# Two attention passes with the engines one step apart, and the node-id preparation moved into the relation pass

## What was changed

**One step apart.** In a soft pass TensorE now transposes the one-hots of `q+2` and fetches quad `q+1` in step `q`, one quad further ahead of VectorE than before. VectorE makes the one-hots of `q+3` first, then adds quad `q-9` (before: `q-8`, at the step's end), then weights `q-8`, scores `q` and does its linking piece. The loads of block numbers into registers stand at `k` = 3 (for the fetch) and at `k` = 0 behind the fetch (for the sum); VectorE's stand at `k` = 1. ScalarE copies for `q+2`. Each pass steps through 202 quads, not 204.

**Ids and links.** The work of stage (3) is split into 13 + 5 pieces plus the closing ones. TensorE's stand in the relation pass at every fourth quad from quad 4 on, in the eighth PSUM bank (`spare_bank`), VectorE's eight quads later; `links` is worked out at VectorE's quad 88, and the bias is added at quad 92. The ring of one-hots of that pass gets 7 quads for 12 (`REL_BUFS`), since the scan's buffers lie in its place. `links_set` is now waited for by GpSimd ahead of its memset of `acc`, in which the ids lie, and TensorE begins the sum pass of layer 0 when the last message is made (`quad_rdy`).

The diff, cut to its core (counts of semaphores and ScalarE's part are left out; the old step is in the listing above):

```diff
+REL_BUFS = 7
+SET_AT = 4
+END_AT = SET_AT + 4 * SETS + 4
+LATER = REL_BUFS + 1
...
+        rel_oh = arena[:, N_OH:N_OH + REL_BUFS * QUAD * P].rearrange("p (q j c) -> p q j c", j=QUAD, c=P)
+        spare_bank = banks[:, 7, :]
...
+                if n == 2:
+                    pool.wait_ge(links_set, 1)
+                else:
                     pool.wait_ge(acc_used, 1)
...
+                    if linking and k == 0:
+
+                        pe.wait_ge(quad_rdy, at_quad[ph] + min(q, NQ_FULL))
+                        pe.wait_ge(diff_rdy, done - 1)
+                        nc.tensor.transpose(turn_bank[:, 0:P], sc_ring[:, (i - 1) % CHUNKS, :], ident).then_inc(sc_turned, 1)
+                    if q + 2 < NQ_FULL:
+                        turn(q + 2)
+                    if q + 1 < NQ_FULL:
+                        if k == 3:
+                            held["blocks"] = blocks_of(ENG.PE, 0, QUAD * (q + 1), BODY)
+                        at = QUAD * ((k + 1) % 4)
+                        fetch(q + 1, held["blocks"][at:at + QUAD])
+                    if 0 <= q - 8 < NQ_FULL:
+                        if k == 0:
+                            held["places"] = blocks_of(ENG.PE, 64, QUAD * (q - 8), BODY, QUAD - 1)
+                        sum_quad(q - 8, held["places"][QUAD * k:QUAD * k + QUAD])
+                    if linking and k == 0:
...
+                turn(0)
+                turn(1)
+                fetch(0, held["blocks"][0:QUAD])
+                steps(body)
...
-            pe.wait_ge(links_set, 1)
+            pe.wait_ge(quad_rdy, NQ)
...
+            def turn_ids(m):
+
+                pe.wait_ge(ids_wide, m + 1)
+                pe.wait_ge(ids_copied, m)
+                for j in range(min(QUAD, BODIES - QUAD * m)):
+                    ins = nc.tensor.transpose(spare_bank[:, j * P:(j + 1) * P], scan_in[m % 2][:, j, :], ident)
...
+                pe.wait_ge(ends_copied, i)
+                what = dst_id[:, half] if i < 4 else dst_local[:, 0:T:BODY]
+                nc.tensor.matmul(spare_bank[0:HEADS, 0:what.shape[1]], ident[:, row:row + 1].to_broadcast([P, HEADS]), what,
+                                 start=True, stop=True).then_inc(tile_ends, 1)
...
+                    if 0 <= q - SET_AT < 4 * SETS:
+                        turn_ids((q - SET_AT) // 4)
+                    if 0 <= q - END_AT < 20:
+                        spread_ends((q - END_AT) // 4)
...
+                def body(i, k, q, linking):
+
+                    if q + 3 < NQ_FULL:
+                        if q + 3 >= QUADS:
+                            dve.wait_ge(agg, at_agg[ph] + QUAD * (q + 4 - QUADS))
+                        hot(q + 3)
+                    if 0 <= q - 9 < NQ_FULL:
+                        if k == 1:
+                            held["bases"] = blocks_of(ENG.DVE, 96, (i - 2) * (QUAD + 1), QUAD, NBX - QUAD)
+                            if i > 2:
+                                dve.wait_ge(scaled, at_scaled[ph] + 2 * (i - 2))
+                        add_quad(q - 9, held["bases"][(k - 1) % 4])
+                    if k == 0 and i > 2:
+                        scale_first(i - 2, blocks_of(ENG.DVE, 96, (i - 3) * (QUAD + 1) + QUAD, 1)[0])
+                    if 0 <= q - 8 < NQ_FULL:
+                        dve.wait_ge(ex_rdy, at_chunk[ph] + i - 1)
+                        rows, ex = weights(QUAD * ((q - 8) % QUADS))
+                        rows = rows.rearrange("p s (h d) -> p s h d", d=HD)
+                        V.tensor_tensor(rows, rows, ex.rearrange("p s (h o) -> p s h o", o=1)
+                                        .to_broadcast([P, QUAD, HEADS, HD]), ALU.mult).then_inc(wgt_rdy, 1)
+                    if q < NQ_FULL:
+                        dve.wait_ge(got, at_got[ph] + q + 1)
+                        dve.wait_ge(quad_in[q % QUADS], 16 * QUAD * (at_in[ph] * quad_turns[q % QUADS] + q // QUADS + 1))
+                        score(q, sc_ring[:, i % CHUNKS, QUAD * HEADS * k:QUAD * HEADS * (k + 1)])
+                    if linking:
+                        pieces[k](i - 1)
                 V.memset(carry[:, :], -BIG)
                 drain()
-                hot(0, 0)
-                hot(1, 1)
-                slots(body)
-                dve.wait_ge(added, at_added[ph] + T)
+                for q in range(3):
+                    hot(q)
+                steps(body)
+                dve.wait_ge(added, at_added[ph] + T_FULL)
...
-            V.tensor_tensor(sc_t, sc_t, rep(be[:], T), ALU.add)
             dve.wait_ge(tr_done, at_turn["2"])
...
+                at = q - LATER
+                if 0 <= at - SET_AT < 4 * SETS and q % 4 == 0:
+                    compare_ids((at - SET_AT) // 4)
+                if at == END_AT - 3:
+                    V.memset(fl_c[:, :, 0:1], 0.0)
+                    V.memset(fl_c[:, :, P:FL], 0.0)
+                    V.tensor_reduce(tile_sel[:], ident.rearrange("p (t h) -> p t h", h=HEADS), AXX, ALU.add)
+                    V.tensor_reduce(head_sel[:], ident.rearrange("p (t h) -> p h t", h=HEADS), AXX, ALU.add)
+                    drain()
+                    V.tensor_scalar(flags[:, 0:CE], flags[:, 0:CE], -BIG, None, ALU.mult)
+                if 0 <= at - END_AT < 20 and q % 4 == 0:
+                    i = (at - END_AT) // 4
+                    to = ids_row[i // 2][:, (i % 2) * (T // 2):(i % 2 + 1) * (T // 2)] if i < 4 else first_local
+                    dve.wait_ge(tile_ends, i + 1)
+                    V.tensor_copy(to, spare_bank[0:HEADS, 0:to.shape[1]]).then_inc(ends_copied, 1)
+                if at == END_AT + 20:
+                    set_links()
+                if at == END_AT + 24:
+                    V.tensor_tensor(sc_t, sc_t, rep(be[:], T), ALU.add)
+                if q >= REL_BUFS:
+                    dve.wait_ge(agg, at_agg["1"] + QUAD * (q - REL_BUFS + 1))
+                V.tensor_tensor(rel_oh[:, q % REL_BUFS, :, :], rep(iota[:, :], QUAD),
```

321 lines of the change are left out of this document (125 added, 196 removed).

## What the kernel has to compute

```python
h = relu(layernorm(x))                      # ahead of each layer
# layer 0: x = x + h + relu(batchnorm(segment_sum(edge_weight * (h @ W)[dst], src) + bias))
# layer 1: x = x + segment_sum((h @ W_rel)[src, edge_type], dst)
# layer 2 (GAT): 8 heads of 16 features
alpha = leaky_relu(a_src . h[src] + a_dst . h[dst])
alpha = exp(alpha - max(segment_max(alpha, dst), 0)[dst]);  alpha /= segment_sum(alpha, dst)[dst]
x = x + segment_sum(alpha * h[src], dst)
# layer 3 (query, key, value): 8 heads of 16 features
scores = sum(Q[dst] * K[src]) / 4 + (edge_attr @ We + be)
p = exp(scores - segment_max(scores, dst)[dst]);  p /= segment_sum(p, dst)[dst]
x = x + segment_sum(p * V[src], dst) @ Wo + bo
```

## Where the time went without the edit

| | us |
|---|---|
| median of 3 runs (5731.12 to 5798.65) | 5755.76 |
| the profiled execution | 5805.98 |
| its span, first to last instruction | 5804.2 |
| message stage, first to last L583 | 283.7 to 1481.4 |
| sum pass of layer 0, L979 | 1516.4 to 1697.9 |
| relation pass, first gather to last | 1806.5 to 2951.2 |
| GAT pass, first gather to last add | 3006.3 to 4313.7 |
| layer 3 pass, first gather to last add | 4373.4 to 5772.6 |

### One profiled run, no edit

The page is one execution under the profiler, slowest core; times in us unless marked ns, Lnnn a source line. Parts: engine busy times, 40 slices in busy tenths (PEclk is TensorE's granted clock), DMA queues, the critical chain, the costliest instruction groups (busy, mean ns, idle before and its releaser), DMA issues.

```text
span 5804.2 us, 57697 instructions
## 1 busy us (share of the span) xinstructions
PE 3228.5 (56%) x17853; PEld 2785.6 (48%) x17853; DVE 2541.6 (44%) x5832; ACT 546.8 (9%) x1141; POOL 3304.0 (57%) x3283
## 2 busy tenths in 40 slices
PE   6633333333785333333346777888864566666666
PEld 5533333333682222232235666666753555555555
DVE  7722222222662111111124555555553666667675
ACT  2200010100001000000001111111111111111111
POOL 2266666666104666666645666666624666666661
PEclk6576666666896555555556666666666888888887
DMA  3311111111553111111111111111102222222221
GB/s 110 125 46 46 44 43 43 43 43 44 182 194 118 46 47 45 47 46 47 46 44 39 47 47 45 47 47 46 47 23 74 84 80 82 80 81 80 80 84 37
DMA packets 162116, 377.36 MB, mean 65 GB/s; under 512 B 59963, under 2 KB 72132, under 8 KB 160892
## 3 DMA queue, kind: packets, MB, share of 16 engines
q0 software_dynamic: 118656, 276.72, 16.5%
q1 hardware_dynamic: 38706, 94.06, 4.5%
q10 hardware_dynamic: 4474, 2.92, 0.2%
HBM read 292.49 MB, written 83.61 MB: 65 GB/s over the span
## 4 chain that ended last, share of the span: by engine, by line
PE 33%; another core or an unknown queue 22%; issue 20%; DVE 19%; DVEq 2%; DMA 2%; POOL 1%; ACTq 0%; ACT 0%; POOLq 0%; SPq 0%
PE banks L823 6%; PE banks L1006 6%; PE banks L799 5%; PE banks L979 3%; PE banks L783 3%; PE banks L789 2%; DVE work L1604 2%; DVE work L1601 2%; PE banks L953 2%; DVE work L1161 2%; DVEq L1025 2%; DVE arena L1067 2%; DVE arena L1034 1%; PE banks L772 1%
## 5 line engine op out<-in xcount | busy, mean ns | idle before, releaser
L599 POOL DMA_INDIRECT work<-rel_table,idx_b x808 | 787.5, 975 | 682.3 <-DMA rel_table<-work 325.1
L613 POOL DMA_INDIRECT work<-kv_table,idx_a x808 | 825.1, 1021 | 556.0 <-PE banks L789 247.2
L613 POOL DMA_INDIRECT work<-gat_table,idx_a x808 | 822.0, 1017 | 477.8 <-issue 222.0
L583 POOL DMA_INDIRECT msgs<-work,idx_a x808 | 807.7, 1000 | 434.6 <-issue 230.6
L1006 PE MATMUL banks<-work,arena 128*128 128x128 f32 x1616 | 409.6, 371 | 750.8 <-issue 695.2
L1006 PEld LDWEIGHTS banks<-work,arena 128*128 128x128 f32 x1616 | 334.1, 270 | 826.6 <-issue 826.0
L799 PE MATMUL banks<-work,arena 128*128 128x136 f32 x3264 | 643.2, 358 | 57.5 <-DVE work L1161 45.8
L799 PEld LDWEIGHTS banks<-work,arena 128*128 128x128 f32 x3264 | 584.1, 259 | 128.7 <-issue 113.8
L943 PE MATMUL banks<-ident_w,arena 128*128 128x128 f32 x824 | 186.6, 369 | 755.8 <-DVE arena L1034 523.0
L1559 DVE TENSOR_TENSOR arena<-iota,dst_local 128x512 f32<-128x512 f32 x202 | 136.2, 695 | 986.5 <-remote 804.7
L1450 DVE TENSOR_TENSOR work<-banks,arena 128x512 f32<-128x512 f32 x204 | 140.8, 690 | 919.8 <-remote 772.5
(11 more groups left out here) (297 smaller groups left out, 4506.8 us busy)
## 6 DMA issues: line engine op xcount, KB each, us to landing
work<-msgs SPq DMA_DIRECT2D x101, 516.0 KB, 4.6
msgs<-work,idx_a POOLq DMA_INDIRECT x808
work<-rel_table,idx_b POOLq DMA_INDIRECT x808
work<-gat_table,idx_a POOLq DMA_INDIRECT x808
work<-kv_table,idx_a POOLq DMA_INDIRECT x808
rel_table<-work SPq DMA_DIRECT2D x25, 512.0 KB, 2.6
attr<-in_edge_attr SPq DMA_DIRECT2D x50, 250.0 KB
rec<-work SPq DMA_DIRECT2D x1, 6400.0 KB, 18.5
```

Source lines behind the costliest of these rows:

```text
L583: nc.gpsimd.indirect_dma_start(msgs, bass.IndirectOffsetOnAxis(ap=idx_a[:, t:t + 1], axis=0), msg_ring[:, t % SPAN, :], None, bounds_check ...
L599: nc.gpsimd.indirect_dma_start(row_ring[:, t % SPAN, :], None, rel_table, bass.IndirectOffsetOnAxis(ap=idx_b[:, t:t + 1], axis=0)).then_in ...
L613: nc.gpsimd.indirect_dma_start(ring[:, t % SPAN, :], None, table, bass.IndirectOffsetOnAxis(ap=idx_a[:, t:t + 1], axis=0)).then_inc(quad_i ...
```

## A guess before measuring

GpSimd was taken as next to the bound, with the ring paced by VectorE and TensorE waiting for each other. Terms −32 + 10 − 20 − 56 − 126 = −224 us took 5755.8 to 5532 us; full range 5400 to 5720.

## Measured

Faster: a run takes 3.6% less time than it did.

The changed kernel took 5559.46 us (median of 4 runs, 5554.66 to 5567.39) against 5775.32 us (4 runs of before); the ratio is 0.9636, with a 95% interval of 0.9569 to 0.9704. The forecast was 5532 us from 5755.76, a ratio of 0.961. Direction and total came out.

A forecast was written before the change was run, and what follows sets the result against it.

The forecast's parts named there:

- What bounds it: Soft passes: GpSimd's work plus 119 us of ring waits, as in the relation pass, decides GAT at 1099 us.
- The stage between: Between messages and sum pass: shorter last message DMA and no id work ahead start L979 at 1484.4; −32 us.
- The same work in the relation pass: Relation pass: moved work holds up GpSimd, 5.7 us for the bias and 4 for the rest; +10 us, bounds 0 and +33.
- Two steps fewer: Ends of both soft passes: two steps of 5.1 us dropped in each; −20 us.
- GAT: Steady GAT pass: one step of distance removes VectorE's waits for sum and fetch; 1155 to 1099, −56 us.
- Layer 3: Steady layer-3 pass: the earlier fetch removes the named wait ahead of L1601; 1233 to 1107, −126 us.
- The pauses go too: Rival, soft passes: "remote" idle time comes from the lockstep and vanishes too; −421 us, 5335 us; chance 0.14.
- No gain in the steps: Rival, soft passes: pauses for instruction fetching remain whatever the step order; −42 us, 5714 us; chance 0.19.
- The slower one: Rival, soft passes: each instruction packet costs 5.2 us of pause; +272 us, 6028 us; chance 0.07.

The follow-up runs named there:

- before_again: The kernel before the change, unchanged, traced a second time on another chip; median 5782 us.
- after: The changed kernel in its first trace, nothing further altered; median 5559.46 us, ratio 0.9636 to the kernel before.
- first pair: The first traces of the kernel before and of the changed kernel; 251.4 us lie between the two.
- group of four kernels: ids_only, apart_only, fetch_only and the changed kernel with VectorE's add ahead of its one-hots (0.9663), measured together on one chip where the kernel before took 5706 us.
- loads_head: ids_only with both of TensorE's loads of block numbers put back at the head of its body; ratio 0.9944 to the kernel before.
- apart_only: The changed kernel with the id work and bias add back between messages and sum pass; 5550.96 us against 5706.09 before, ratio 0.9710.
- after_again: The changed kernel, unaltered, run once more on the chip of before_again; ratio 0.9657 to the kernel before.
- ids_only: The changed kernel with the old step order back in both soft passes, still 202 quads and moved id work; 5600.72 us against 5706.09 before, ratio 0.9817.
- fetch_only: The changed kernel with the fetch still a quad ahead, but VectorE adding q-8 at the step's end as before; 5513.60 us, ratio 0.9664.
- second pair: Later traces of the kernel before and the changed kernel on one chip; spans 5770.7 and 5571.5 us.

## Afterwards

### Why the prediction was right, and where not

**What bounds it.** That GpSimd's work plus pauses which no engine's work explains would be next was right as far as the traces go. It holds in both passes at once: 6.00 us a step (1211.6 / 202), where 5.8 was worked out. The step that was mis-sized is the 119.0 us of ring waits carried over from the relation pass: it came to 161 and 159 us.

**The stage between.** −32 forecast, −33.7 and −39.7 measured. The cause was right, the id work ahead of L979. The number is partly luck: 5.7 us of it were the long last message DMA, which before_again does not have, and a landing of 5.6 us where the first piece takes 3.6 (1477.45 to 1481.06 in after) made up for a hand-over of 4.11 us that was taken as 1.57.

**The same work in the relation pass.** +10 forecast. The first pair shows −10.5, the second +12.2, and the group of four kernels 12. Pauses of this pass differ by 30 us between executions (81.7 in one trace of the changed kernel, 112.5 in the other), so one trace could not have told it. What is seen of it row by row is the gather beside the bias. It takes 7.16 us in both traces of the changed kernel, and 6.56 to 7.41 in the nine other runs that add the bias in this pass, some 6 us more than its neighbours of 0.94. The Trainium skill ("SBUF — State Buffer", section "Who interferes with whom") says that a VectorE instruction with two SBUF inputs contends only with a GpSimd instruction that reads SBUF, and infers that a `tensor_tensor` leaves the generating of descriptors for DMAs alone. The gather beside this two-input add doesn't bear that inference out, and the measurement decides. The rest of the 12 us is spread over shorter pieces and was not traced to rows; the bound of +33 was not reached.

**Two steps fewer.** −20 forecast, −39 to −49 measured. The two quads themselves came to 12 and 13 us a pass, 26 in all, where loads_head has the loads still at the seam. The remaining 13 to 23 us come with the other edits and are not taken apart: the ends of one and the same step differ by 9 us between traces (layer 3: 50.4 in apart_only, 40.2 in after_again).

**GAT.** −56 forecast, −38 and −29 measured, inside its bounds of 0 and −134. The mechanism held in part: the wait for the fetch is gone and GpSimd is next, but the distance gives 20 to 23 us, and some 9 (scaled between chips) were there in ids_only already. The wait for the sum did not vanish, it moved to the head of the step (426.0 us ahead of L1088), and fetch_only shows that it needed no removing. The size was off by the pauses above.

**Layer 3.** −126 forecast, −121 and −99 measured. The size came out nearly right, with a cause missing. The sum took the named wait for L823 ahead of L1601 (126 us) as removed by the fetch ahead and counted nothing else. The distance gives 78 us (ids_only against its group); the other 20 us of the second pair are there without it, in the kernel whose two register loads have left the seam. I had counted that seam in GAT alone, as 59.6 us of TensorE's time, though GAT shows only 4 to 9 us of it. The 110.4 us ahead of L816 in the earlier trace rows were the sign: the groups of lines put them down to "issue", and behind them stood VectorE's scan, and behind that TensorE's wait for the scan, the 154.6 us ahead of L842. That the wrong split adds up to nearly the right total is luck.

**The rivals.** "The pauses go too" is refuted: 161 and 159 us remain. "No gain in the steps" is refuted by the passes. The slower one asked for a price of pause for each instruction packet. The packets of the two stretches are as many as before (78 and 79), 79 each, while the pauses fell to 161 and 159 us, 2.0 us each from 2.6 and 3.8, so a packet has no fixed price. The page "Runtime: NRT & Kernel Launch" of the Trainium skill (section "Instruction fetch mechanics") calls the cost of such a refill mostly hidden; nothing here speaks against it.

```profile
q8 instruction: 47, 0.77, 0.3%
q14 instruction: 32, 0.26, 0.1%
```

These are the queues of the GAT stretch (3050 to 4170), which answer to the earlier trace rows.

### What to carry to other kernels

When engines wait for each other around one step, one step of distance on one side of the loop can be enough: here the fetch ahead alone gave all of it, some 100 us in the two passes, and the late add and the turned order gave nothing more. An idle time put down to "issue" ahead of the first instruction of a body deserves the same attention as a wait with a name: two register loads of 1.3 us stood there, and moving them behind work that nobody waits for was worth 20 to 68 us in one pass, and 4 to 9 in the other. Work moved out of a gap into a pass beside the pacing engine still costs what it holds up there (about 12 of 41 us here). And a long instruction in one trace, as the 6.70 us DMA, is worth a look in a second trace before a term is built on it.

### What was not expected of the hardware

TensorE, with 397 us of work in 1134, falls into stretches in which each product takes 2 to 3.5 us and the profile shows nothing that it waits for, while GpSimd issues gathers without a break. With 1.0 us of small memsets behind every fourth gather they do not occur, in a pass of 1197.6 us. With 0.2 or 0.4 us the length of the pass stays within 2 us of what it was (1154.1, 1154.6, 1156.2), although some 43 and 85 us of rests were added. And the two soft passes, with their different work, have lengths within 6 us of each other in every kernel that fetches ahead: 1205.5 to 1227.6 us in one group, 1195.5 to 1200.8 in the other.
